# A four-layer graph network on one core: the third edge pass mixes gathered groups and sorted blocks, blocks run on without a break, and sorted low numbers are spread by one transfer for two batches

**Profile.** The page is one execution under the profiler, slowest core; times in us unless marked ns, Lnnn a source line. Parts: engine busy times, 40 slices in busy tenths (PEclk is TensorE's granted clock), DMA queues, the critical chain, the costliest instruction groups (busy, mean ns, idle before and its releaser), DMA issues.

```text
span 8595.1 us, 148874 instructions
## 1 busy us (share of the span) xinstructions
PE 5476.8 (64%) x36784; PEld 4264.6 (50%) x36785; DVE 4178.8 (49%) x13587; ACT 2499.0 (29%) x7676; POOL 6233.1 (73%) x6409
## 2 busy tenths in 40 slices
PE   5333333333477767677777777777777777785667
PEld 2222222222366656344444444466767677775556
DVE  5555555565677776222222222244444444448776
ACT  4444444444322221222222222222111111122221
POOL 2777777777577775777777777677777777757775
PEclk7555555555566776555555555555555555558887
DMA  6111111111122222333333333322222222213332
GB/s 156 14 14 14 14 14 14 14 14 14 36 51 50 50 50 44 87 114 114 114 114 113 116 114 105 121 50 41 41 41 40 41 41 41 41 35 82 84 83 64
DMA packets 432477, 515.37 MB, mean 60 GB/s; under 512 B 226241, under 2 KB 366561, under 8 KB 407069
## 3 DMA queue, kind: packets, MB, share of 16 engines
q0 software_dynamic: 204912, 162.46, 12.6%
q1 hardware_dynamic: 227245, 350.02, 12.4%
HBM read 265.36 MB, written 246.66 MB: 60 GB/s over the span
## 4 chain that ended last, share of the span: by engine, by line
POOL 56%; issue 24%; DVE 8%; PE 7%; DVEq 3%; DMA 1%; POOLq 1%; ACT 0%; SPq 0%; ACTq 0%
POOL arena L634 56%; DVE tbuf L1593 4%; DVE tbuf L1587 2%; PE ps_agg L972 2%; PE ps_t L1095 1%; DMA arena<-table,ibuf 1%; PE ps_wide L1082 1%; PE ps_wide L1280 1%; PE ps_t L1231 1%; DVE msg L1613 0%; DVEq L458 0%; DVEq L1610 0%; PE ps_h L1231 0%; DVEq L1356 0%; PE ps_wide L1079 0%
## 5 line engine op out<-in xcount | busy, mean ns | idle before, releaser
L634 POOL DMA_INDIRECT arena<-table,ibuf x3328 | 3160.9, 950 | 1140.0 <-issue 1044.2
L634 POOL DMA_INDIRECT arena<-nodes,ibuf x3072 | 3069.5, 999 | 1120.9 <-issue 918.3
L972 PE MATMUL ps_agg<-mem_a,arena 128*32 128x80 f32 (+1 forms) x4736 | 637.0, 321 | 789.2 <-DVEq L1356 786.7
L972 PE MATMUL ps_agg<-mem_b,arena 128*32 128x80 f32 (+1 forms) x4736 | 600.2, 309 | 681.4 <-DVEq L1356 671.9
L972 PEld LDWEIGHTS ps_agg<-mem_a,arena 128*32 128x32 f32 (+1 forms) x4736 | 558.0, 163 | 883.2 <-DVEq L1356 822.7
L1151 PE MATMUL ps_wide<-w2f,ht 33*128 33x462 f32 (+1 forms) x1372 | 973.0, 899 | 0.0
L972 PEld LDWEIGHTS ps_agg<-mem_b,arena 128*32 128x32 f32 (+1 forms) x4736 | 523.1, 155 | 760.6 <-DVEq L1356 719.8
L1379 DVE TENSOR_TENSOR big<-big,ps_agg 32x80 f32 (+1 forms) x592 | 138.6, 234 | 1389.9 <-PE ps_agg L972 1338.4
L1151 PEld LDWEIGHTS ps_wide<-w2f,ht 33*128 33x128 f32 x1372 | 440.8, 330 | 550.5 <-issue 508.0
L1593 DVE TENSOR_SCALAR tbuf<-iota,at_f 128x256 bf16<-128x256 bf16 x2940 | 646.4, 298 | 9.6 <-issue 9.6
L1349 DVE TENSOR_TENSOR arena<-arena,ew_s 128x256 f32<-128x256 f32 x520 | 221.2, 425 | 804.8 <-DMA arena<-table,ibuf 413.3
(11 more groups left out here) (349 smaller groups left out, 9337.7 us busy)
## 6 DMA issues: line engine op xcount, KB each, us to landing
table<-tbuf SPq DMA_DIRECT2D x98, 1089.0 KB
table<-tbuf SPq DMA_DIRECT2D x98, 1039.5 KB
idx_a<-lows_d SPq DMA_DIRECT2D x300, 192.0 KB
arena<-table,ibuf POOLq DMA_INDIRECT x3328, 2.4
arena<-nodes,ibuf POOLq DMA_INDIRECT x3072
table<-tbuf SPq DMA_DIRECT2D x25, 1024.0 KB, 4.3
tbuf<-lows_d SPq DMA_DIRECT2D x120, 192.0 KB
idx_a<-lows_d SPq DMA_DIRECT2D x60, 224.0 KB
```

Of the source, the lines that this page charges most:

```text
L634: nc.gpsimd.indirect_dma_start(out=INTO[s][:, k, c, 0:WIDTH[s]], out_offset=None, in_=TABLE[s], in_offset=bass.IndirectOffsetOnAxis(ap=ibu ...
L972: last = nc.tensor.matmul(ps_agg[ROW0[s]:ROW0[s] + CHN[s], 0:WIN], narrow[:, k, c, 0:CHN[s]], onehots[b][:, c, :], start=(c == 0), stop=(c ...
```

**Starting point.**

| | before |
|---|---|
| median of three runs | 8596.76 us |
| profiled execution, its own time | 8596.9 us |
| its span in the profile | 8595.1 us |
| PE busy | 5476.8 us (64%) |
| DVE busy | 4178.8 us (49%) |
| ACT busy | 2499.0 us (29%) |
| POOL busy | 6233.1 us (73%) |
| chain that ended last, by engine | POOL 56%, issue 24%, DVE 8%, PE 7% |

**Task.**

```python
h = relu(layernorm(x))                       # ahead of each layer
# layer 0: msg = (h @ w[rel])[src] * edge_weight1 ; x += segment_sum(msg, dst)
# layer 1: three Chebyshev terms, so two edge sums that follow one another
def prop(v):
    return segment_sum(w_hat[:, None] * v[src], dst, num_segments=n)   # w_hat = -dinv[dst]*ew*dinv[src]
Tx1 = prop(x)
Tx2 = 2.0 * prop(Tx1) - x
out = relu(x @ W[0] + Tx1 @ W[1] + Tx2 @ W[2] + b)
# layer 2: 86 relations, attention tanh(relu(x_hat . y_hat)), sum by dst; msg = h[src] @ W_rel
# layer 3: segment_sum(h[src], dst) / degree
```

**Change tried.** Pass 2 no longer gathers all groups. It takes 26 turns of one sorted block and four gathered groups, as pass 1, with the weights and splits of pass 1. The sorted groups now alternate with the gathered ones (four and four) in place of lying ahead of them, so that tiles of nodes become whole all along the pass. Two tiles are normalised at once (`norm_pair`), and their rows of `table2` are made in four pieces (`build_piece`), one behind each batch; ScalarE issues the stores. The term of a tile's own rows needs them turned ahead of the pass (`turn_own_rows`). In passes 1 and 2 the parts of a batch are handled in a pipeline over three batches, and in all three mixed passes the next block's first batches start before the present block is added. The low numbers of the slots are broadcast by one transfer for two batches into two places, where four places took one batch each.

```diff
-BLOCKS = {1: 26, 4: 34}
+BLOCKS = {1: 26, 2: 26, 4: 34}
+TURN = 2 * SBG
+HALVES = NG // TURN
-GROUPS = [NG, NG - PG[1], NG, NG, NG - PG[4]]
+GROUPS = [NG, NG - PG[1], NG - PG[2], NG, NG - PG[4]]
-HALF = [(0, 21), (21, 22)]
+PIECES = [(0, 11), (11, 11), (22, 11), (33, 10)]
+PAIRS = NT // 2
-BANKS = 4
+BANKS = 3
...
+        def gathered(s, i, k):
+            return i * SLOTS + k if s in (0, 3) else i * TURN + (SBG + k)
...
-                    for q, (b0, n) in enumerate(BATCHES):
-                        sp.wait_ge(s_from, (BEFORE[h] * NBATCH + q + 1) + i * NBATCH)
+                    for q in range(0, NBATCH, 2):
+                        b0, n = BATCHES[q][0], BATCHES[q][1] + BATCHES[q + 1][1]
+                        sp.wait_ge(s_from, (BEFORE[h] * NBATCH + q + 2) + i * NBATCH)
...
@@ ScalarE @@
+            def build_piece(t, h):
+                r0, n = PIECES[h]
...
+                act.wait_ge(s_t2[h % 2], t * 64 + (16 if h < 2 else 48))
+                for a in range(2):
+                    nc.scalar.copy(row_stage[a][h % 2][:, 0:n, PAIR:PAIR + D],
+                                   O[:, bass.ds(t * (2 * D) + a * D, D)].unsqueeze(1).to_broadcast([P, n, D]))
+                for j, a, at, r, m in piece_rounds(h):
+                    act.wait_ge(s_round, t * BUILT + j + 1)
+                    nc.scalar.copy(row_stage[a][h % 2][:, at:at + m, 0:PAIR],
+                                   made_banks[j % BANKS][:, 0:m * PAIR].rearrange("p (r c) -> p r c", c=PAIR)).then_inc(s_copied, 1)
...
+                    act.dma_start(view[:, r0 * ROW2:(r0 + n) * ROW2],
+                                  row_stage[a][h % 2][:, 0:n, :].rearrange("p r c -> p (r c)")).then_inc(s_t2[h % 2], 16)
...
@@ TensorE @@
+                def pick_weighed(i, f, first, last):
+                    if first:
+                        pick(i, f, 0)
+                        pick(i, f, 1)
+                    for q in range(NBATCH):
+                        if q + 2 < NBATCH or not last:
+                            pick(i, f, q + 2)
+                        if q in HIDDEN[s]:
+                            multiply_group(s, i, HIDDEN[s][q], f)
+                        if s == 1:
+                            t = 4 * i + (4 * f + q // 2)
+                            own_products(t) if q % 2 else turn_own(t)
+                        send(i, f, q)
+                        if s == 2:
+                            build_and_norm(i, f, q, first)
...
+                def build_and_norm(i, f, q, first):
+                    if q > 0 or not first:
+                        next_piece(pe, (q - 1) % 4, made, built, build_piece)
+                        if q % 4 == 0:
+                            next_pair(pe, i * TURN + (f + q // NBATCH) * TURN, made, norm_pair)
+                def pick_turn(i, f, last):
+                    for e in range(UNIT[s]):
+                        for q in range(NBATCH):
+                            if q + 1 < NBATCH or e + 1 < UNIT[s] or not last:
+                                pick(i, f * UNIT[s] + e, q + 1)
+                            send(i, f * UNIT[s] + e, q)
...
@@ VectorE, between passes 1 and 2 @@
+                V.tensor_tensor(hb, ub, over(cols(mask, i, 1), D), ALU.mult).then_inc(tile[1]["h_staged"], 1)
-            sum_edges(2)
+            clear_sums(2)
+            dve.wait_ge(blk[1]["u_stored"], 16 * NB)
+            split_rows(1, lambda i: ubuf[1][i])
...
+            pick_and_sum(2, 1)
```

More of the change, by code:

```diff
@@ L214, in gnn_kernel @@
         stat = sb("stat", [P, 3, 4, BT])
-        hst = sb("hst", [P, 2 * D])
-        ht = sb("ht", [D + 1, P])
-        sums_t = sb("sums_t", [P, P])
+        hst = sb("hst", [P, P])
+        ht = sb("ht", [P, P])
+        sums_t = sb("sums_t", [P, 2 * P])
         t0buf = [flat[:, j * 4 * R0 * D:(j + 1) * 4 * R0 * D] for j in range(2)]
[L219 to L225, removed]
+        hst4, ht4 = sums_t[:, 0:P], [mem_a[:, j * P:(j + 1) * P] for j in range(2)]
+        ht2 = sums_t[0:2 * D, 0:P]
+        tsq = sb("tsq", [P, 2 * D])
+        tcent = sb("tcent", [P, 2 * D])
+        tmean = sb("tmean", [P, 2])
+        tdev = sb("tdev", [P, 2])
+        iota_i = arena[:, 2752:2752 + P].bitcast(I32)
         iota = sb("iota", [P, P])
@@ L377, in gnn_kernel @@
         s_xs = sem("rows_split")
-        s_bc = [sem(f"low_numbers_spread_{j}") for j in range(RING)]
+        s_bc = [sem(f"low_numbers_spread_{j}") for j in range(RING // 2)]
         s_from = sem("sources_compared")
@@ L460, in bounds_of_group, with pairs_whole @@
             return start.with_bounds(min_val=0, max_val=N - 1), more
[L462 to L467, removed]
-            with eng.If(now > before):
-                with eng.Fori(before, now) as t:
-                    step(t)
[L471 to L477, removed]
+        def pairs_whole(eng, g):
+            return eng.value_load(whole[0:1, bass.ds(g, 1)], min_val=0, max_val=PAIRS)
@@ new lines, in next_pair, with next_piece @@
+        def next_pair(eng, g, done, step):
+            now = pairs_whole(eng, g)
+            before = eng.snap(done, min_val=0, max_val=PAIRS)
+            with eng.If(now > before):
+                step(eng.snap(done, min_val=0, max_val=PAIRS - 1))
+                eng.reg_add(done, done, 1)
+        def next_piece(eng, h, made, built, step):
+            before = eng.snap(built, min_val=0, max_val=PAIRS)
+            with eng.If(eng.snap(made, min_val=0, max_val=PAIRS) > before):
+                step(eng.snap(built, min_val=0, max_val=PAIRS - 1), h)
+                if h == len(PIECES) - 1:
+                    eng.reg_add(built, built, 1)
@@ new lines, in each_left_pair, with piece_rounds @@
+        def each_left_pair(eng, done, step):
+            before = eng.snap(done, min_val=0, max_val=PAIRS)
+            with eng.If(before < PAIRS):
+                with eng.Fori(before, PAIRS) as t:
+                    step(t)
+        def piece_rounds(h):
+            r0, n = PIECES[h]
+            return [(4 * h + 2 * j + a, a, j0, r0 + j0, m) for j, (j0, m) in enumerate(((0, 7), (7, n - 7))) for a in range(2)]
+        def gathered(s, i, k):
+            return i * SLOTS + k if s in (0, 3) else i * TURN + (SBG + k)
@@ new lines, in turn_group, with sorted_column, irregular_groups @@
+        def turn_group(s, i, f, k):
+            return gathered(s, i, k) + f * (gathered(s, 1, k) - gathered(s, 0, k))
+        def sorted_column(i, e, b):
+            first = 0 if 2 * b <= HALVES else SBG - TURN * (HALVES - SECOND)
+            return (2 * TURN * CH) * i + (e * TURN + first) * CH
+        def irregular_groups(eng, s):
+            with eng.Fori(0, HALVES) as i:
+                with eng.Fori(0, SBG) as k:
+                    yield i * SBG + k, i * TURN + k
+            if BLOCKS[s] > HALVES:
+                with eng.Fori(HALVES, BLOCKS[s]) as i:
+                    with eng.Fori(0, SBG) as k:
+                        yield i * SBG + k, i * TURN + (k + SBG - TURN * (HALVES - SECOND))
@@ L593, in _ @@
             spread_lows(0)
-            sp.wait_ge(sums[1]["all_added"], 1)
             store_nodes(1, 1, lambda i: ubuf[1][i])
+            spread_lows(1)
+            sp.wait_ge(s_from, BEFORE[2] * NBATCH + RING)
             edge_array(idx_a, et86, s_et86)
[L598 to L607, removed]
             store_nodes(3, 3, lambda i: cols(H, i, D))
-            spread_lows(1)
+            spread_lows(2)
             for i in range(NB):
@@ L761, in lay_out_rows @@
                 if s == 0:
[L762 to L772, removed]
+                    for a, b in SORT_PARTS:
+                        with act.Fori(a, b) as i:
+                            for e in range(2):
+                                for j in range(SORT):
+                                    c, k = divmod(e * SORT + j, SLOTS)
+                                    lay_out_next(s, 3 * i + c, k)
+                                    if j in (0, 2, 3):
+                                        weights_by_bucket(2 * i + e, sorted_column(i, e, b), (0, 2, 3).index(j))
+                                act.wait_ge(s_lturned, 2 * i + e + 1)
+                                act.wait_ge(s_lows, i * 32 + (16 * e + 16))
+                                carry_wait(act)
+                                nc.scalar.copy(low_row[:, :], ps_h[0:NBK, 0:CAP]).then_inc(s_lrowed, 1)
                     with act.Fori(3 * SORTS, STEPS) as i:
@@ L775, in lay_out_rows, with split_rows @@
                             lay_out_next(s, i, k)
[L776 to L784, removed]
+            def split_rows(h, e, of, between=None):
                 for i in range(NB):
@@ L787, in split_rows @@
                     nc.scalar.copy(part(i, 0), by_tile(of(i))).then_inc(s_xh, 1)
+                if between:
+                    between()
                 for i in range(NB):
@@ L798, in pick_block @@
                         b, at = q % 2, ((BEFORE[h] + e) * NBATCH + q) + i * (UNIT[s] * NBATCH)
[L799 to L811, removed]
```

(163 more changed lines are left out.)

444 lines of the change are left out of this document (246 added, 198 removed).

**Predicted.** The prediction took GpSimd's gathers to bound pass 1 and TensorE to bound the changed pass 2. From 8597 us it took 605 for pass 2, added 110, took 55 for passes 1 and 4: about 8050 us, range 7790 to 8400.

**Outcome.** Change in run time: +1.1%.

The changed kernel takes 8695.2 us, the median of six runs (8687.8 to 8701.5), against 8597.85 us for the kernel before (six runs too, the three named at the head among them): a ratio of 1.0111 with a 95% interval of 1.0098 to 1.0124, so 1.1% slower. The profiled execution has a span of 8686.7 us.

| stretch | before, us | after, us | difference |
|---|---|---|---|
| start to pass 1 | 2284.5 | 2289.7 | +5 |
| pass 1 | 1152.3 | 1140.2 | -12 |
| pass 2 | 2163.5 | 2305.2 | +142 |
| pass 3 | 2145.6 | 2141.4 | -4 |
| pass 4 to the end | 849.1 | 810.1 | -39 |

What follows compares the result with a forecast made beforehand.

Steps and rivals of the forecast that it cites:

- I put a turn at 58 us with waits: Pass 2: each of 26 turns takes 58 us including waits, 1510 us in all, saving 605 us.
- 70 us a turn at the low clock and 43 at the full one: Pass 2: TensorE's summed work per turn, from pass 1's work, the table's matmuls and the normalisation's products.
- the 25 forecast: Pass 2: TensorE's work carried over from pass 1, 30 us a turn at clock 0.69, less some 5 for own rows.
- 37 us for the table's matmuls alone: Pass 2: TensorE's matmuls for the table add 37 us a turn at clock 0.50.
- Denser work should lift its clock to 0.7 or 0.8: Pass 2: fuller turns raise TensorE's clock from 0.50 to 0.7 or 0.8, as in pass 1 or a little above.
- TensorE takes over from GpSimd as the bound: Pass 2: TensorE's work, not GpSimd's 42 us of gathers, sets the length of a turn, put at 58 us.
- The way to the other side: Pass 2 rival: clock stays 0.50, normalisations stall TensorE some 5 us each; turn 82 us, whole 8670 us; slower, chance 0.08.
- 15 were forecast: Pass 1: joined blocks save 15 us, as gathers fill all of the time.
- 40 were forecast: Pass 4: joined blocks save about 40 us, as a turn took some 45 us for gathers needing 42.
- the 2115 that the prediction counted: Pass 2 before the change: gathering 208 groups took 2115 us, the base for the 605 us saving.
- 110 were forecast: Added around pass 2: about 80 us splitting and turning rows before it, about 30 for last pairs and pair indices after.

**Why the prediction was wrong.**

The prediction was 8050 us in a range of 7790 to 8400, faster with a chance of 0.90. The kernel became 1.1% slower, 8695.2 against 8597.85 us.

**The main cause.** The changed third edge pass (pass 2) issues half the gathers, but its other work now stands in a chain of waits between three engines, each working its queue in order, and a turn of that chain takes twice as long as the gathers that it should have lain beneath. A turn (one sorted block, four gathered groups, 1.88 pairs of node tiles normalised and made into table rows) takes 84.8 us. With the pairs taken out of the turns and done behind them (8746.7 us in all), a turn took 42.6 us, about its 32 gathers, and a pair by itself 24.7 us. In the turns a pair costs 22.4 us. So interleaving hid 2.3 us of 24.7, and pass 2 went from 2163.5 to 2305.2 us although 832 gathers at 1.28 us, some 1060 us, were gone.

**The failing step: "I put a turn at 58 us with waits".** The prediction put TensorE's work at 70 us a turn at the low clock and 43 at the full one, so some 50 to 55 us at the 0.7 to 0.8 that it assumed, and left 3 to 8 us for waits. TensorE's work was 54.7 us. The waits were 30 us. 10.1 us a turn are sends that wait for VectorE: the rows to be sent were picked two batches earlier, but their last split stands in VectorE's queue behind the weighing of the batch that TensorE has only just picked. 6.4 and 6.7 us are the two waits of the normalisations, for the staged sums and for the normalised rows; 3.5 us is the wait until a block has been added. The error of the turn, 26.8 us, times 26 is 697 us, which is more than the whole miss of 645 us. Three runs show that it was waiting and not work. With each piece of the table built between a pick and its send, in place of behind the send, the same work took 8317.2 us, 378 us less than the changed kernel and 3.2% less than the kernel before, at an unchanged 54 us of TensorE work a turn. With the normalisation left out in place of that, it took 8324.7 us, 370 us less, though only about 1 us of TensorE's work a turn went with it. With both, 7997.5 us and a turn of 58.4 us, of which TensorE worked 88%.

That TensorE's work came out near the assumed sum was luck, as two errors nearly cancelled. The clock was 0.58 in place of 0.7 to 0.8. And the work was less than was put down: with the pairs done behind the turns, TensorE was busy 26.9 us a turn at a clock of 0.67, near the 25 forecast, but a pair took it only 15.1 us at a clock of 0.50, so 28 us a turn, where the sum had 37 us for the table's matmuls alone.

The trace of the kernel before could have shown part of it. There VectorE's first operation of a normalisation already waited 1.78 us for TensorE (164.0 us over 92), and that wait was free as long as gathers of 10 us a group covered it. Two more rows of it, 3500 to 5500 us, are TensorE's product and transposition of a normalisation:

```profile
L1135 PE MATMUL ps_z<-w,sums_t 128*128 128x32 f32 x184 | 55.8, 397 | 138.4 <-ACT sums_t L886 138.4
L1140 PE MATMUL ps_h<-ident,hst 128*32 128x128 f32 x93 | 36.6, 394 | 0.0
```

The product waited 1.5 us for the staged sums (138.4 us over 92 tiles), and the transposition not at all: between the two stood the table matmuls of the tile before (9.93 us in the tile that begins at 4406 us). The change moved these away, so that nothing stands there while VectorE normalises, and the same transposition now waits 3.7 us a pair (150.3 over 41), the 6.7 us a turn above. The prediction carried the busy times over into a full turn and took all waits together for 3 to 8 us. Other orders, such as VectorE's splits ahead of the weighing or table matmuls between product and transposition as before, were not tried. The Trainium skill, page "PSUM — Partial Sum Buffer", section "Engine vs sequencer instructions", says that ScalarE's and VectorE's queues are strictly first in, first out and that matmuls start in program order. The trace agrees: TensorE stood 3.65 us for the staged sums and 3.83 us for the normalised rows with the next pick behind them in its queue, and that pick ran 0.05 us after the transposition was through.

**"Denser work should lift its clock to 0.7 or 0.8": wrong, and of less weight.** The granted clock of pass 2 rose from 0.50 only to 0.58. It didn't rise with density: at 65% busy it was 0.58, and at 88% busy, in the run with the new order and without the normalisation, 0.60.

**"TensorE takes over from GpSimd as the bound": wrong for this kernel.** No engine bounded it; TensorE was idle 35% of pass 2. It became the bound only in the run with the new order and without the normalisation.

**The way to the other side came near in number, and only half in mechanism.** It was put as a clock of 0.50, a stall of about 5 us for each normalisation, a turn of 82 us and 8670 us in all; the turn was 84.8 us and the whole 8695.2. That the numbers are so near is luck. Its 82 us were 70 us of work and some 12 of waiting; measured were 54.7 and 30. The clock was 0.58, the two waits of a pair came to 7.2 us, and more than half of the waiting lay outside the normalisation. All outcomes slower than before stood in the text with a chance of 0.08, too small for a sum that put three engines' work into a pass without following one batch through it.

**What held.** Pass 1 stays bound by its gathers: 1.30 us each against 1.32, and 12 us gained where 15 were forecast. Pass 4 gained 39 us where 40 were forecast. Its granted clock rose from 0.88 to 0.95. Whether the joined blocks or the shared transfers of low numbers brought this was not tried apart. Passes 0 and 3 stayed within about 5 us. Pass 2 now has 25 us ahead of its first turn and 76 us behind the last. Some 48 us of that were there before (2163.5 us against the 2115 that the prediction counted), so about 52 us were added where 110 were forecast; this is why the whole missed by less than the turns did.

**What to carry to other kernels.**

Work moved beneath another stage is hidden only if the engine that waits in that stage has it to do while it waits; follow one batch through all queues and write down who waits at each step, before busy times are added up. When two engines hand a batch back and forth, put the independent work between the hand-over and the wait (pick, build, send), not behind the wait (pick, send, build): the order alone was worth 378 us of 8695 here. Look too at what the old order hid, before work is moved out of it. And when a pass is no longer bound by its transfers, each small wait that they had covered is on the path.

**What the runs showed of the hardware.**

TensorE's granted clock did not follow its busy share. It was 0.60 in pass 2 at 88% busy (the run with each piece of the table built ahead of a send, and the normalisation left out), 0.50, the lower of its two levels (1.2 GHz), at 61% with the pairs done by themselves behind the turns, and 0.95 in pass 4 of the changed kernel at 68%. The Trainium skill, page "TensorE: Matmul & The Clock Gate", section "What's actually happening", says that the clock is set by how busy TensorE has recently been. Between these stretches the trace doesn't agree with that if busy is read as the profile's busy share of a whole stretch. Here another stage's clock was no guide to a stage with other matmuls. What keeps it low in pass 2 was not tried and stays open.

Issuing a gather took GpSimd no longer beside more transfers: in that same run with TensorE busy 88% the DMA engines were busy 51% at 174 GB/s, and an issue still took 0.98 us (697.36 over 712), against 0.97 us in pass 2 of the kernel before (1610.09 over 1657), where they were busy 35% at 111 GB/s. How long a gather took to land was not compared.
